# Queries' high weights against both parts of the tokens in one product of 512 columns

### What is the reference?

```python
def block(x):
    n = layernorm(x)
    q, k, v = (einsum('bsd,hed->bhse', n, W) for W in (W_Q, W_K, W_V))
    scores = where(causal, -1e9, einsum('bhse,bhme->bhsm', q, k) / sqrt(128))
    z = einsum('bhsm,bhme->bhse', softmax(scores), v)
    x = x + layernorm(einsum('bhse,hde->bsd', z, W_O))
    n = layernorm(x)
    g = silu(n @ ternary(w1).T) * (n @ ternary(w3).T)
    return x + layernorm(g @ ternary(w2).T)
```

### Which lines change?

For heads 1 to 14, the high weights of the queries meet the high and the low tokens in one product of 512 columns for each of the four chunks: columns 0 to 255 of the bank collect the products with the high tokens, columns 256 to 511 those with the low tokens. The low weights then meet the high tokens in a product of 256 columns, into the first half. VectorE forms the low part in two operations: the first half, scaled, less the high part goes to `rest`; the second half, scaled, plus that goes to `qt`. Heads 0 and 15 are as before. `LAST` is 15.

```diff
+        def two_sums(op):
+
+            return 0 < op[1] < LAST
...
             def result_lo(op):
                 dve.wait_ge(s_acc_hi, SPLIT[op] + 1)
                 hi, lo, src = result_places(op)
-                if op[0] == "Q":
+                if op[0] == "Q" and two_sums(op):
+                    place = rest[:, rests[0] % 2, 0:ROWS]
+                    rests[0] += 1
+                    nc.vector.scalar_tensor_tensor(place, src, SCALE, f32(hi), ALU.mult, ALU.subtract
+                                                   ).then_inc(s_rest, 1)
+                    dve.wait_ge(s_rest, rests[0])
+                    nc.vector.scalar_tensor_tensor(lo, bank(op)[:, ROWS:2 * ROWS], SCALE, place, ALU.mult, ALU.add
+                                                   ).then_inc(s_acc_free, 1)
+                elif op[0] == "Q":
                     nc.vector.scalar_tensor_tensor(lo, src, SCALE, f32(hi), ALU.mult, ALU.subtract
                                                    ).then_inc(s_acc_free, 1)
...
             def queries(op):
                 head = op[1]
                 take_turn(op)
+                own = xnt.rearrange("p a c (j s) -> p a c j s", s=P)
+                if two_sums(op):
+
+                    for c in range(C):
+                        nc.tensor.matmul(bank(op).rearrange("p (b j i) -> p b j i", b=2, i=OWN),
+                                         w_kqo[:, head % 2, 0, D + c * E:D + (c + 1) * E], own[:, :, c, :, 0:OWN],
+                                         start=(c == 0), stop=False)
+                        ins = nc.tensor.matmul(bank(op)[:, 0:ROWS].rearrange("p (j i) -> p j i", i=OWN),
+                                               w_kqo[:, head % 2, 1, D + c * E:D + (c + 1) * E], own[:, 0, c, :, 0:OWN],
+                                               start=False, stop=(c == C - 1))
+                    ins.then_inc(s_acc, 1)
+                    return
                 dst = bank(op)[:, 0:ROWS].rearrange("p (j i) -> p j i", i=OWN)
-                own = xnt.rearrange("p a c (j s) -> p a c j s", s=P)
                 for c in range(C):
                     for n, (a, b) in enumerate(TERMS):
```

### What did one profiled run look like?

The page is one execution under the profiler, slowest core; times in us unless marked ns, Lnnn a source line. Parts: engine busy times, 40 slices in busy tenths (PEclk is TensorE's granted clock), DMA queues, the critical chain, the costliest instruction groups (busy, mean ns, idle before and its releaser), DMA issues.

```text
span 357.1 us, 5275 instructions; the slowest of 8 cores (355.6 to 357.1 us)
## 1 busy us (share of the span) xinstructions
PE 346.1 (97%) x1982; PEld 301.5 (84%) x1982; DVE 264.1 (74%) x563; ACT 158.5 (44%) x333; POOL 93.8 (26%) x83
## 2 busy tenths in 40 slices
PE   6999999999999999999999999999999999999993
PEld 5988989888988898889888898898888878978882
DVE  5964496889772677875879678768797768678993
ACT  1484662456362353663432636443526245333320
POOL 3362841244222042412240412242401201211001
PEclk9899999999999999999999999999999999999999
DMA  7977365121762020222130121220200300820001
GB/s 198 304 228 249 92 209 203 59 71 50 220 226 85 2 71 27 80 62 88 60 90 0 29 61 59 89 88 1 51 39 5 85 0 3 266 89 0 2 0 59
DMA packets 9097, 32.13 MB, mean 90 GB/s; under 512 B 1136, under 2 KB 1264, under 8 KB 8304
## 3 DMA queue, kind: packets, MB, share of 16 engines
q1 hardware_dynamic: 9072, 31.79, 28.7%
HBM read 31.26 MB, written 0.52 MB: 89 GB/s over the span
## 4 chain that ended last, share of the span: by engine, by line
PE 90%; DVE 4%; DMA 1%; POOL 1%; ACT 1%; issue 1%; SPq 0%; POOLq 0%; DVEq 0%
PE accum L1108 12%; PE score L1108 12%; PE accum L1134 9%; PE score L1171 9%; PE accum L1120 6%; PE score L1376 4%; PE tp L1237 4%; PE tp L1189 4%; PE accum L1280 3%; PE tp L1280 3%; PE accum L1402 3%; PE accum L1210 2%; PE tp L1239 2%; PE score L1210 2%; PE accum L1149 2%; PE accum L1249 2%
## 5 line engine op out<-in xcount | busy, mean ns | idle before, releaser
L600 POOL TENSOR_TENSOR w_kqo<-raw_kqo,w_kqo 128x512 fp32r<-128x512 f32 x16 | 20.7, 1295 | 145.3 <-ACT w_kqo L677 145.3
L737 ACT ACTIVATE probs<-score,small 128x512 f32<-128x512 f32 x48 | 32.8, 687 | 55.4 <-DVE small L937 39.4
L1108 PE MATMUL score<-tokens,w_kqo 128*128 128x512 f32 x192 | 47.5, 396 | 0.0
L1108 PE MATMUL accum<-tokens,w_kqo 128*128 128x512 f32 x192 | 46.4, 390 | 0.0
L1108 PEld LDWEIGHTS accum<-tokens,w_kqo 128*128 128x128 f32 x192 | 36.0, 188 | 7.8 <-DVE w_kqo L818 0.2
L1108 PEld LDWEIGHTS score<-tokens,w_kqo 128*128 128x128 f32 x192 | 35.1, 188 | 6.9
L590 POOL TENSOR_TENSOR w_kqo<-raw_kqo,w_kqo 128x1024 fp32r<-128x1024 f32 x14 | 33.9, 2420 | 13.5 <-ACT w_kqo L673 13.5
L1171 PE MATMUL score<-keys,qt 128*128 128x512 f32 x144 | 36.5, 396 | 0.3 <-DVE qt L830 0.2
L1134 PE MATMUL accum<-w_v,tokens 128*128 128x512 f32 x144 | 33.5, 391 | 0.0
L1171 PEld LDWEIGHTS score<-keys,qt 128*128 128x128 f32 x144 | 26.2, 188 | 6.7 <-DVE qt L830 0.7
L1134 PEld LDWEIGHTS accum<-w_v,tokens 128*128 128x128 f32 x144 | 26.8, 188 | 5.5
(11 more groups left out here) (163 smaller groups left out, 754.3 us busy)
## 6 DMA issues: line engine op xcount, KB each, us to landing
raw_kqo<-wkqo SPq DMA_DIRECT2D x14, 512.0 KB, 3.6
ternary_f<-w SPq DMA_DIRECT2D x2, 2816.0 KB, 13.3
raw_kqo<-wkqo SPq DMA_DIRECT2D x18, 256.0 KB, 2.7
raw_v<-wv SPq DMA_DIRECT2D x7, 512.0 KB, 3.8
ternary_f<-x SPq DMA_DIRECT2D x8, 256.0 KB, 6.1
ternary_f<-w SPq DMA_DIRECT2D x1, 1536.0 KB, 9.8
tokens_f<-w SPq DMA_DIRECT2D x1, 1536.0 KB, 9.8
ternary_f<-w SPq DMA_DIRECT2D x1, 1280.0 KB, 8.6
```

The costliest lines, as they stand in the source:

```text
L600: nc.gpsimd.tensor_tensor(w_kqo[:, n % 2, 1, 2 * D:3 * D], raw_kqo[:, 2 * D:3 * D], f32(w_kqo[:, n % 2, 0, 2 * D:3 * D]), ALU.subtract).th ...
L737: nc.scalar.activation(probs[:, PLACES[n]:PLACES[n] + HALF], score[n][:, :], ACT.Exp, bias=negmax[:, t:t + 1], scale=1.0 if n == 1 else -1 ...
L1108: ins = nc.tensor.matmul(bank(op)[:, :], w_kqo[:, head % 2, a, c * E:(c + 1) * E], xnt[:, b, c, half_of(half)], start=(c == 0 and n == 0), ...
```

### How long did it take before?

| What | Value |
| --- | --- |
| time, median of 3 runs | 359.16 us (358.34 to 359.54) |
| the profiled execution: its own time | 358.91 us |
| its span on the slowest core | 357.1 us (cores: 355.6 to 357.1) |
| TensorE products, busy | 346.1 us, 97% of the span |
| weight loads, busy | 301.5 us, 84% |
| VectorE, busy | 264.1 us, 74% |
| ScalarE, busy | 158.5 us, 44% |
| GpSimd, busy | 93.8 us, 26% |
| share of TensorE in the chain of waits | 90% |
| granted TensorE clock, mean of each core | 0.994 to 0.999 |

### What was expected?

The prediction took TensorE to bound the kernel (busy 97% of the span, 90% of the chain of waits). Its terms, -1.5 us for the products and +0.4 us in head 13, gave -1.1 us: 358.0 us, between 357.0 and 359.7.

### What happened to the run time?

The kernel now needs 3.7% more time.

The kernel takes 372.33 us instead of 358.99 (median of four runs each): ratio 1.0372, 95% interval 1.0360 to 1.0384, which is 13.3 us slower. The profiled execution took 372.34 us, its span is 370.5 us.

The account below looks back on a forecast made before the run.

Parts of the forecast that it names:

- it costs nothing there: Head 7: VectorE's 0.45 us delay ends the last transposed-weights split near 160.75, ahead of TensorE's use at 161.26; no cost.
- The wait of TensorE near the end of head 13: TensorE already waits 0.74 us for VectorE there; the added delay was to show in full, about 0.4 us.
- The saving of 1.5 us: Queries' products on TensorE: fewer, longer products save 0.07 to 0.15 us a head, say 0.11; 1.5 us over 14 heads.
- the added delay, exposed in six heads: VectorE's 0.45 us exposed in six heads that also cut or sum weights: +1.2 us, 360.4 us; chance of slower 0.13.

### Why was the prediction wrong?

It forecast 358.0 us, slightly faster, within 357.0 to 359.7; the kernel took 372.33, against 358.99 before.

**The main cause.** The added VectorE operation (0.42 us and a handover) pushed a one-column sum, a few operations behind it, past the start of a GpSimd operation that splits the next head's weights. Both inputs of the sum lie in SBUF. It started 0.29 to 0.30 us ahead of the split before and 0.16 to 0.17 us behind it afterwards, in all 14 heads that the change touches, and then took 2.24 us instead of 0.15: up to the split's end. That is 14 x 2.1 = 29 us of VectorE. The GpSimd operation waits for ScalarE and so didn't move along with the sum. Four runs show that this collision is the cause. With the sum moved ahead of the added operation, and all else as changed, the kernel took 359.94 us. With the GpSimd operation held until the sum was made, 361.17 us. With the added VectorE operation alone, on the old products, 372.47 us. With the new products alone, 359.09 us.

**The failed step: "it costs nothing there".** The prediction moved VectorE's work by 0.45 us and asked whether TensorE, the next user of the third split of transposed weights, would notice. Not at that point, and that was right. It didn't ask what the operations right behind would meet on the other engines. The timeline before has the sum right behind that split, and the GpSimd operation 0.30 us behind the sum's start, less than the 0.45 us of the delay; neither is in the prediction. What it put at nothing cost 2.1 us of VectorE in each of the 14 heads. The wait of TensorE near the end of head 13, which the prediction took as a plain backlog of 0.74 us, goes by the trace back to such a collision too. The timeline of the kernel before has it:

```profile
276.56 0.47 DVE L882 TENSOR_SCALAR is_less<-ternary_f,small 128x512 f32<-128x512 f32 x1
276.59 2.68 POOL L590 TENSOR_TENSOR w_kqo<-raw_kqo,w_kqo 128x1024 fp32r<-128x1024 f32 x1 [0.95 <-ACT w_kqo L673]
277.06 2.76 DVE L884 SCALAR_TENSOR_TENSOR ternary<-ternary_f,small,is_less 128x512 fp32r<-128x512 f32 x1
```

The operation at 277.06 takes 0.75 us in the other cases, and here 2.76, with the GpSimd operation running beside it; VectorE then had no idle time until it freed TensorE's bank at 281.20. The prediction forecast 0.4 us more for this wait, and it grew from 0.74 to 1.27 us. That this is close is luck: in the changed kernel it is the sum that stands there until the GpSimd operation ends, and the cut takes 0.75 us.

The Trainium skill, "SBUF — State Buffer", section "SBUF: two separate sides", says that VectorE and GpSimd share a pair of SBUF ports under an exclusive lock held for the whole instruction, and that a VectorE operation with two SBUF inputs, or in a mode that uses two ports, has to wait while a GpSimd operation that reads SBUF has it. The trace agrees: the sum ended 0.02 us after the 2.39 us split. By that rule and the timeline before, a delay just above 0.30 us costs VectorE some 2 us a head; that is an estimate from the split's 2.40 us. The ports themselves no trace here shows.

**The saving of 1.5 us: mis-sized; it measured nothing.** The prediction divided the 1.52 us of a group by its twelve products, 0.127 us each, and set that against a rate of 0.228 to 0.242 us for long products. But 0.08 to 0.09 us of the group is a slow start of its first product, in the old form (0.20 us to the next start instead of 0.118) and in the new (0.32 instead of 0.235). Inside a group, the 256 columns go at 0.118 us and the 512 at 0.23 to 0.24, the same time for a column; the weight loads that fell away had run beside the products. Groups measure 1.52 us before and 1.51 with the new products, and the kernel with these alone is level (ratio 1.0003, 0.9991 to 1.0015).

**The direction of the risk.** The prediction named the added delay, exposed in six heads, as the way to a slower kernel, at 360.4 us. It looked in the right place with the wrong size: a head lost not 0.45 us of VectorE but 2.55 (less in head 13, where the cut no longer waits), and in head 3 alone the kernel became 5.5 us longer.

**From VectorE's loss to the time.** VectorE is 30.5 us busier, and 13.3 us show at the end. In head 3, where it also makes four sums over the weights, TensorE stood 2.45 us, and on the core profiled its clock then was at half for 6.8 us, which cost 3.1 us more: 5.5 us in one head. In the profiled execution all eight cores had this wait, and the clock parts them: three had half clock there for 6.8 us (spans 369.8 to 370.5 us), three for 3.4 us (368.2 to 369.4), two not at all (367.1). Why they differ stays open. In eleven other heads the time from one split of GpSimd to the next grew by 0.3 to 1.5 us, 8.4 us together (in the last of them to the next sum), and in two by nothing: there the slack of VectorE takes up part of the loss or all of it. TensorE's single waits in these heads are up to 1.3 us; some of the 8.4 us stands behind no wait that the trace names.

### What carries over to other kernels?

Before an operation is added to an engine with slack, follow everything behind it in that engine's queue, and ask for each operation what runs beside it on the other engines, above all VectorE operations with two SBUF inputs next to GpSimd operations. A distance of 0.3 us between two such starts is a margin that a change can use up, though no line of the program shows it. And a mean cost for each instruction, taken from a short group, has the group's first instruction in it: compare groups with groups.

### What did the hardware show?

- A VectorE operation on one column took 2.24 us instead of 0.15 because it started 0.17 us after a GpSimd operation of 2.39 us. The wait goes by what is left of the GpSimd operation, and not by the work of the one that waits.
- Which operations wait depends on what they read. In the kernel with the sum moved ahead, beside the same GpSimd operation, a VectorE split that reads a PSUM bank and an SBUF tensor (0.28 us) and a reciprocal of one column (0.15 us) kept their times. A comparison of one tensor with a scalar, SBUF to SBUF, waited: 2.38 us instead of 0.48. The Trainium skill, "VectorE: DVE Perf Modes", section "Mode 2×_2P — use both read ports for one tensor", says that such an operation in float32 can read its one tensor through both ports; that agrees with the wait.
- It seems to go the other way too: in the kernel before, GpSimd's split took 2.68 us instead of 2.40 when it started 0.03 us behind a comparison of 0.47 us.
- Around the wait of 2.45 us without products, the granted clock of TensorE fell from 1.00 to 0.50 (1.2 GHz) on six cores: on three of them 0.2 to 0.8 us before the wait ended, and for 6.8 us; on three 0.3 to 1.7 us after it ended, and for 3.4 us. On two cores with a wait of that size it stayed at 1.00.
